# A two-layer feature-interaction kernel, unrolled, with four-field blocks and plain fp32 contraction in layer 1

## The edit

All four tiles are unrolled. `emb` gets two halves, so a look-up no longer reads a copied index nor waits for the tile before. Each of the 128 rows holds a block of four fields, and its six pairs are formed from four selected rows, `xs` (three in SBUF, one in PSUM); 34 left-over pairs have a matmul of their own. Products are not split: `main` is six fp32 matmuls and one for the left-over pairs. `e_diag` has two buffers instead of four, `gram_sb` two halves, `gram` is taken two groups at a time, and layer 2 of a tile runs in three bursts of 13 matmuls. The diff, cut:

```diff
-                        pool.wait_ge(emb_lo_done, tile * PARTS + (p + 1))
-                        nc.gpsimd.tensor_copy(idx[:, p * PF:(p + 1) * PF], ...).then_inc(idx_ready, 1)
...
+            for t in range(TILES):
                 for p in range(PARTS):
+                    if t >= 1:
+                        pool.wait_ge(looked_up[p], 16 * PF * t)
+                    if t >= 2:
+                        pool.wait_ge(emb_lo_done, PARTS * (t - 2) + p + 1)
                     for f in range(p * PF, (p + 1) * PF):
                         pool.indirect_dma_start(
-                            emb[:, f * D:(f + 1) * D], None, tables[f],
+                            emb[:, t % 2, f * D:(f + 1) * D], None, tables[f],
...
+            def select(c, i):              # PE: two of the four fields
...
+                for a in range(2):
+                    k = 2 * i + a
+                    mm = nc.tensor.matmul(sel_ps[i][:, a, :], sel_r[:, k * P:(k + 1) * P],
+                                          samples(c % COLS * CB, CB), start=True, stop=True)
+            def main(c, i):
+                pe.wait_ge(mult_done[i], c + 1)
...
+                for a in range(SEG):       # SEG = 3, i = 0, 1
+                    k = SEG * i + a
+                    mm = nc.tensor.matmul(x1_ps[:, :], w0_sb[:, k, :], prod[:, ring(c, i), a, :],
+                                          start=(k == 0), stop=False)
-                        nc.tensor.matmul(x1_ps[:, :], w0_hi[:, k, :], hi, start=(k == 0), stop=False)
-                        nc.tensor.matmul(x1_ps[:, :], w0_hi[:, k, :], lo, start=False, stop=False)
-                        mm = nc.tensor.matmul(x1_ps[:, :], w0_lo[:, k, :], hi, start=False, stop=False)
...
+            def turn_x1(c):
+                pe.wait_ge(x1_taken, c + 1)
+                pe.wait_ge(rows_taken, min(c + 2, N))
...
+            def gram(c, i):
...
+                if c > 0 or i > 0:
+                    pe.wait_ge(g_taken, 2 * c + i)
+                for a in range(2):         # each: the three fp32r matmuls of before
...
+            for s in range(N):             # PE's program, N = 16 columns
+                more = s + 1 < N
+                turning = s % COLS == COLS - 1
+                if turning:
+                    main(s, 0)
+                if more:
+                    select(s + 1, 0)
+                    select(s + 1, 1)
+                if not turning:
+                    main(s, 0)
+                if s > 0:
+                    gram(s - 1, 0)
+                main(s, 1)
+                if more:
+                    select_left(s + 1)
+                main_left(s)
+                if s > 0:
+                    gram(s - 1, 1)
+                if more:
+                    emb_rows(s + 1)
+                if s % COLS == COLS - 2 and s + 2 < N:
+                    turn_emb(s // COLS + 1)
+                if s in BURST_OF:          # s = 5, 7, 8, 9, 11 to 15
...
+                    layer2(t, z_ps, b * BF, (b + 1) * BF)
+                turn_x1(s)
+            for m in range(2):
+                tower1(m)
+            gram(N - 1, 0)
+            gram(N - 1, 1)
+            for m in range(2, 4):
+                tower1(m)
+            layer2(last, z_last_ps, 0, F)
...
+            def products(c):               # DVE
...
+                multiply(o[:, 0:2, :], x[:, 1:3, :], spread(x[:, 0, :], 2))
+                multiply(o[:, 2, :], x[:, 2, :], x[:, 1, :]).then_inc(mult_done[0], 1)
+                multiply(prod[:, ring(c, 1), :, :], spread(sel_ps[1][:, 1, :], SEG), x).then_inc(mult_done[1], 1)
-            def products_lo(tile, n):
...
+            def take_fields(c):            # ACT
...
+                copy(xs[:, c % 2, 0:2, :], sel_ps[0][:, :, :]).then_inc(xs_done[0], 1)
+                copy(xs[:, c % 2, 2, :], sel_ps[1][:, 0, :]).then_inc(xs_done[1], 1)
-            def products_hi(tile, n):
```

More of the change, by code:

```diff
@@ L43 @@
 COLS = P // CB
+N = TILES * COLS
 NG, GB = 4, 8
 GF = F + 1
[L46 to L49, removed]
 SPLIT = 2 * F
@@ L52 @@
 PF = F // PARTS
-LAST = STEPS - 1
 E = B - P
 LROWS = 96
[L58 to L90, removed]
@@ L93, in t_uses @@
[L93 to L111, removed]
@@ L114, in count @@
[L114 to L126, removed]
+SLOTS = 4
+SEG = 3
+CHUNKS = 2 * SEG
+DIFFERENCES = ((0, 1, 6, 31), (0, 2, 12, 23), (0, 3, 7, 22))
+TRIPLES = P - 3 * F
@@ new lines, with blocks_of_fields, left_pairs @@
+LEFT = 34
+LEFT_ROWS = LEFT
+PAIRS = ((0, 1), (0, 2), (1, 2), (0, 3), (1, 3), (2, 3))
+BURSTS = 3
+BF = F // BURSTS
+BURST_OF = {5: (0, 0), 7: (0, 1), 8: (0, 2), 9: (1, 0), 11: (1, 1), 12: (1, 2), 13: (2, 0), 14: (2, 1), 15: (2, 2)}
+Z_TAKES = BURSTS + 1
+def blocks_of_fields():
+    blocks = [tuple((i + a) % F for a in base) for base in DIFFERENCES for i in range(F)]
+    return blocks + [(j, j + F // 3, j + 2 * F // 3, j) for j in range(TRIPLES)]
+def left_pairs():
+    pairs = [(i, i) for i in range(TRIPLES, F)]
+    for j in range(TRIPLES, F // 3):
+        t = (j, j + F // 3, j + 2 * F // 3)
+        pairs += [(t[0], t[1]), (t[1], t[2]), (t[2], t[0])]
+    return pairs
@@ new lines, in rows_of_blocks, with place @@
+def rows_of_blocks():
+    blocks, left = blocks_of_fields(), left_pairs()
+    wanted = {}
+    for p, (u, _) in enumerate(left):
+        wanted[p] = u
+    row_of = {}
+    def place(p, seen):
+        for b, block in enumerate(blocks):
+            if wanted[p] in block and b not in seen:
+                seen.add(b)
+                if b not in row_of or place(row_of[b], seen):
+                    row_of[b] = p
+                    return True
+        return False
+    for p in wanted:
+        assert place(p, set())
+    free = [p for p in range(P) if p not in wanted]
+    out = [None] * P
+    for b, block in enumerate(blocks):
+        if b in row_of:
+            p = row_of[b]
+            first = wanted[p]
+            rest = list(block)
+            rest.remove(first)
+            out[p] = (first, *rest)
+        else:
+            out[free.pop()] = block
+    return out, left
@@ L195, in build, with flat @@
-        h2_late = x1_sb[:, 1, 0:2 * P].rearrange("p (k n) -> p k n", n=P)
+        def flat(x, n):
+            return x.rearrange("p a b -> p (a b)")[:, 0:n]
+        n0 = (CHUNKS + 1) * H
+        w0a_sb, w0b_sb = flat(prod[:, 0, :, :], n0), flat(prod[:, 1, :, :], n0)
+        sel_sb = flat(xs[0:SPLIT, 0, :, :], (SLOTS + 1) * P)
+        dense3_sb, wt1d3_sb = xs[0:LROWS, 1, 0, :], xs[0:LROWS, 1, 1, :]
+        wt1_hi, wt1_lo = (wt_split[:, 0, a, :].rearrange("p (k n) -> p k n", n=M1) for a in range(2))
@@ new lines, in build @@
+        wt2_hi, wt2_lo = (wt_split[:, 1, a, :].rearrange("p (k n) -> p k n", n=M2) for a in range(2))
+        z_split = flat(embT, 4 * E).rearrange("p (s k n) -> p s k n", s=2, n=E)
+        z_hi, z_lo = z_split[:, 0, :, :], z_split[:, 1, :, :]
+        h1 = flat(xs[:, 1, :, :], 4 * E).rearrange("p (k n) -> p k n", n=E)
+        h1_hi, h1_lo = h1_split[:, 0, :, :], h1_split[:, 1, :, :]
+        h2 = xs[:, 0, 0:2, 0:E]
+        h1_late = prod[:, 0, 0, :].rearrange("p (k n) -> p k n", n=P)
+        h2_late = prod[:, 0, 1, 0:2 * P].rearrange("p (k n) -> p k n", n=P)
@@ L198, in build @@
         sel_ps = [ps(f"sel_ps{i}", [P, 2, 512]) for i in range(2)]
+        left_ps = sel_ps[0][0:LEFT_ROWS, 0, :]
+        z_ps = sel_ps[0][:, 1, 0:P]
         x1_ps = ps("x1_ps", [P, 512])
         t_ps = ps("t_ps", [P, 512])
[L201 to L206, removed]
+        gram_ps = ps("gram_ps", [P, 2, 512])
         h1_ps = [sel_ps[m // 2][:, m % 2, 0:E] for m in range(M1 // P)]
-        h2_ps = [x1_ps[:, 0:E], sel_ps[0][:, 0, 0:E]]
@@ L230, in build @@
         embT_done = sem("embT_done")
[L231 to L237, removed]
+        sel_done = [sem(f"sel{i}_done") for i in range(2)]
+        left_sel_done = sem("left_sel_done")
+        xs_done = [sem(f"xs{i}_done") for i in range(2)]
+        mult_done = [sem(f"mult{i}_done") for i in range(2)]
+        left_mult_done = sem("left_mult_done")
         main_done = sem("main_done")
         x1_taken = sem("x1_taken")
-        diag_in = [sem(f"diag_in{i}") for i in range(COLS)]
+        xT_full = sem("xT_full")
+        xT_hi_done = sem("xT_hi_done")
+        xT_lo_done = sem("xT_lo_done")
+        rows_full = sem("rows_full")
+        rows_taken = sem("rows_taken")
+        diag_in = [sem(f"diag_in{i}") for i in range(2)]
         g_done = sem("g_done")
@@ L262, in build, with step, ring, freed @@
         y_out = sem("y_out")
+        STEP_A, STEP_B, STEP_LEFT = 1, 2, 3
+        def step(c, which):
+            return 3 * c + which
+        def ring(c, i):
+            return (2 * c + i) % 3
+        def freed(c, i):
+            k = 2 * c + i - 3
+            return None if k < 0 else step(k // 2, STEP_A + k % 2)
+        def takes(t, b):
+            return Z_TAKES * t + b + 2
         block = ctx.enter_context(nc.Block())
@@ L282, in _ @@
```

(284 more changed lines are left out.)

432 lines of the change are left out of this document (114 added, 318 removed).

## The computation

```python
e = jnp.stack([tbl_0[ids[:, 0]], ..., tbl_38[ids[:, 38]]], axis=1)    # (512, 39, 16)
x, outs = e, []
for W in (W0, W1):                                # (128, 39*39), (128, 128*39)
    inter = (x[:, :, None, :] * e[:, None, :, :]).reshape(B, last * F, D)
    x = jnp.einsum('bid,hi->bhd', inter, W)       # (512, 128, 16)
    outs.append(x.sum(axis=-1))
h = jnp.concatenate([*outs, dense_ctx], axis=1)   # (512, 272)
h = jnp.maximum(h @ W_top1 + b_top1, 0.0)         # 512 wide
h = jnp.maximum(h @ W_top2 + b_top2, 0.0)         # 256 wide
y = h @ W_top3
```

## Where the time went without the edit

| | |
|---|---|
| timed runs | 319.84, 319.70, 319.02 us; median 319.7 |
| span of the profiled execution (no other time of it is given) | 317.2 us, mean granted PE clock 0.941 |
| busy: PE, weight loads, DVE, ACT, POOL | 217.7, 185.0, 169.2, 157.9, 171.7 us |
| PE's first 58.5 us | idle but for a few instructions |
| chain that ended last | POOL 40%, PE 29%, issue 17%, ACT 7%, DVE 3%, DMA 2% |

### Its profile

How to read it: one execution, slowest core, us unless ns; L and a number is a source line. 1 busy time by engine, 2 the same in 40 slices (tenths; PEclk the granted TensorE clock), 3 DMA queues, 4 the chain that set the end, 5 groups by cost and what they waited for, 6 DMA issues and landing times.

```text
span 317.2 us, 3944 instructions
## 1 busy us (share of the span) xinstructions
PE 217.7 (69%) x1224; PEld 185.0 (58%) x1224; DVE 169.2 (53%) x198; ACT 157.9 (50%) x245; POOL 171.7 (54%) x169
## 2 busy tenths in 40 slices
PE   0000000588987069999943999999199999969996
PEld 0000000455666057889842878998187899859994
DVE  7910000088785049986723588757269975854300
ACT  1200000535455078973543889256298934789412
POOL 5877777777877778778777877877400000000000
PEclk9999999999599769999985799999789999999999
DMA  7930000001121111011120101111110001020000
GB/s 216 382 95 6 6 7 6 7 6 11 20 28 21 15 18 15 5 25 14 19 27 9 23 5 16 16 25 13 19 20 0 10 10 20 6 33 5 2 0 0
DMA packets 26232, 9.37 MB, mean 30 GB/s; under 512 B 22174, under 2 KB 25310, under 8 KB 26093
## 3 DMA queue, kind: packets, MB, share of 16 engines
q1 hardware_dynamic: 21229, 7.96, 10.4%
q0 software_dynamic: 4992, 1.29, 5.3%
HBM read 6.67 MB, written 0.00 MB: 21 GB/s over the span
## 4 chain that ended last, share of the span: by engine, by line
POOL 40%; PE 29%; issue 17%; ACT 7%; DVE 3%; DMA 2%; POOLq 1%; ACTq 0%; DVEq 0%
POOL emb L324 39%; PE gz_ps L453 8%; ACT gram_sb L578 4%; PE x_ps L421 3%; PE x_ps L422 2%; PE x_ps L423 2%; PE sel_ps L402 2%; DMA emb<-tbl_dram,idx 1%; PE gz_ps L361 1%; PE gz_ps L443 1%; DVE prod L755 1%; PE gz_ps L445 1%; PE gz_ps L444 1%; DVE prod_lo L737 1%; ACT embT L578 1%
## 5 line engine op out<-in xcount | busy, mean ns | idle before, releaser
L324 POOL DMA_INDIRECT emb<-tbl_dram,idx x117 | 128.2, 1096 | 40.2 <-issue 32.6
L737 DVE TENSOR_TENSOR prod_lo<-prod,prod_hi 128x1024 fp32r<-128x1024 f32 x48 | 58.6, 1221 | 26.4 <-ACT prod_hi L578 24.2
L361 PE MATMUL gz_ps<-ident_sb,emb_split 128*78 128x128 f32 x48 | 11.6, 411 | 86.7 <-DVE emb_split L737 86.7
L578 ACT ACTIVATE prod_hi<-prod 128x1024 fp32r<-128x1024 f32 x64 | 60.5, 946 | 17.4 <-DVE prod L755 16.6
L755 DVE TENSOR_TENSOR prod<-sel_ps,base_sb 128x1024 f32<-128x1024 f32 x48 | 58.4, 1219 | 15.5 <-PE sel_ps L402 14.5
L361 PEld LDWEIGHTS gz_ps<-ident_sb,emb_split 128*78 128x78 f32 x48 | 8.2, 180 | 88.2 <-issue 87.1
L324 POOL DMA_INDIRECT emb<-tbl_dram,ids_sb x39 | 40.5, 1038 | 14.3 <-issue 11.6
L421 PE MATMUL x_ps<-prod_hi,w_hi 128*128 128x512 f32 x96 | 41.1, 428 | 4.6 <-DVE prod_lo L737 2.6
L578 ACT ACTIVATE gram_sb<-gz_ps 128x320 f32<-128x320 f32 x64 | 42.6, 774 | 2.6 <-PE gz_ps L445 2.6
L737 DVE TENSOR_TENSOR emb_split<-emb,emb_split 128x208 f32<-128x208 f32 x12 | 4.2, 374 | 71.9 <-ACT emb_split L578 71.9
L422 PE MATMUL x_ps<-prod_lo,w_hi 128*128 128x512 f32 x96 | 39.5, 411 | 0.0
(11 more groups left out here) (89 smaller groups left out, 288.0 us busy)
## 6 DMA issues: line engine op xcount, KB each, us to landing
w_sb<-w_dram SPq DMA_DIRECT2D x1, 2496.0 KB
e_diag<-e_rows SPq DMA_DIRECT2D x128, 19.5 KB, 2.0
emb<-tbl_dram,idx POOLq DMA_INDIRECT x117
wt_sb<-wt_dram SPq DMA_DIRECT2D x2, 512.0 KB, 12.6
emb<-tbl_dram,ids_sb POOLq DMA_INDIRECT x39
prod<-w0a_dram SPq DMA_DIRECT2D x1, 448.0 KB
prod<-w0b_dram SPq DMA_DIRECT2D x1, 448.0 KB
prod<-sel_dram SPq DMA_DIRECT2D x1, 312.0 KB
```

The costliest lines, as they stand in the source:

```text
L324: pool.indirect_dma_start(emb[:, f * D:(f + 1) * D], None, tables[f], bass.IndirectOffsetOnAxis(ap=rows_of[:, f:f + 1], axis=0),).then_inc ...
L361: mm = nc.tensor.transpose(emb_ps(q)[0:SPLIT, k * P:(k + 1) * P], emb_split[:, :, 4 * q + k], ident_sb[:, :])
L578: return nc.scalar.activation(o, i, ACT.Copy)
L737: return nc.vector.tensor_tensor(o, whole, hi, ALU.subtract)
```

## A guess before measuring

Look-ups and then PE set the end before; afterwards PE alone would hold the fourth turning near 218 us. Adding 88 + 13 = 101 us gives 319, and 2.5 for timed runs about 322 us, range 313 to 333.

## On the chip

Change in run time: +0.74%.

The changed kernel takes 322.73 us (median of 8 runs, 320.42 to 325.60) against 319.77 us of the kernel before (8 runs, 318.92 to 321.59). Medians are of all runs, but ratios leave out the executions more than 1.5% above their kernel's fastest (here 325.32 and 325.60 us). The ratio is 1.0074, with an interval of 1.0039 to 1.0109: slower by 0.7%. The profiled execution took 322.79 us, its span 321.0 us, at a mean granted clock of 0.963.

What follows compares the result with a forecast made beforehand.

Steps and rivals of the forecast that it cites:

- The look-ups stop holding PE: GpSimd's look-ups: PE's fourth turning of embeddings, at 228.86 us before, would no longer be held by their last landing.
- 214 was estimated: Landing of the fourth tile's last look-up: near 214 us, where it was 227.9 before.
- The cause: Look-ups: quicker than 1,096 ns, as index copies go and low-part subtractions become shorter products; undisturbed ones take 0.94 us.
- A plain fp32 matmul of 512 columns at 0.89 us: PE, layer 1's contraction: plain fp32 matmuls cost about 0.89 us per 512 columns, against 0.23 for fp32r.
- The fourth turning near 218, held by PE and no longer by look-ups: PE's turning of the fourth tile's embeddings: near 218 us, counting PE's steps from the second tile's landing.
- 2 to 3 were said: PE's hand-over stalls where a tile is turned: 2 to 3 us.
- Five layer-2 bursts behind that turning, where one tile's matmuls lay, 5.9 us more: PE behind the fourth turning: five layer-2 bursts of 13 matmuls, 14.8 us, replace one tile's 8.9, adding 5.9.
- 101 us from the turning to the end, 319 in all, 322 timed: PE's end stretch: 88 + 13 = 101 us after turning near 218; timed runs lie 2.5 above the 319 span.
- Slower because the contraction is dearer: Layer 1 on PE: 4.4 to 6.2 us per column, net +1.1 after selection; slower overall at chance 0.55.

## Review

### Why the time came out as it did

A "turning" is the step in which PE transposes a tile's embeddings, the first that needs the tile's look-ups. The main cause: the plain fp32 contraction gives PE about 20 us more work from the second tile's turning on, and in the rewritten schedule nearly all of that is added to the time. A column's contraction is seven plain fp32 matmuls at 0.86 us, 6.0 in all, instead of 19 fp32r ones at 0.23, 4.4 in all. Over the 13 columns that follow this is about 21 us. PE's busy time rose by 19.7 us in the rewritten kernel, against the same kernel with 19 fp32r matmuls a column and no low parts (177.9 to 197.6), and by 20.8 us when the contraction alone was put into the kernel before (179.3 to 200.1). The second rise is too small by the clock: 12.7 us of the busy time before were at a granted clock of 0.5, and only 3.6 us after. By the matmul rows shown in the last section, 45% of busy time at that clock is lost, so at one clock I estimate rises of 21 and 25 us; what makes the second larger wasn't traced.

What became of the work differs. In the kernel before, PE stood idle for 24.2 us in that stretch, 16.7 of it for look-ups; the contraction filled most of this (5.2 idle us remained), so the stretch grew by only 1.8 us. It also began 6.3 us sooner, as the look-ups ran quicker without the subtractions of the low parts, and the kernel got faster: 314.7 us, a ratio of 0.987. In the rewritten kernel PE's idle time is nearly the same with the dear contraction as with the cheap matmuls, 15.9 and 16.7 us: it is hand-overs between engines inside coarse steps, which more PE work doesn't fill. There the contraction costs nearly its full price, 322.7 against 303.2 us.

So the 3 us of loss are a sum of two large terms: the rest of the rewrite, with the splitting of products gone, is worth about 17 us (303.2 against 319.8), and the dearer matmuls take 19.5 back. How much of the 17 us belongs to the rewritten schedule and how much to the missing splitting work is open, as a rewritten kernel that makes true high and low parts was not run. With the plain contraction in both schedules, the new one is the slower by 8 us: 322.7 against 314.7.

Point by point:

- *The look-ups stop holding PE.* Right for PE's waits: the last look-up landed near 207 us, where 214 was estimated, a miss of 7 us that did no harm, as PE came to the turning ten us later. With every look-up of the last three tiles left out, no wait at a turning got shorter and the median was 322.0 us, though three of twelve runs took only 317.2 to 317.7, which is unexplained; with two thirds of them out, the kernel before fell to 287.6. The cause was right too: the look-ups' mean fell from 1,096 to 947 ns when only the contraction and its splitting were changed. The Trainium skill, page "SBUF — State Buffer", section "Who interferes with whom", says that a DVE instruction with two SBUF inputs contends with a GpSimd instruction that reads SBUF; the trace agrees: look-ups beside the low-part subtractions took 1,378 ns in the mean, and 946 with VectorE idle.
- *A plain fp32 matmul of 512 columns at 0.89 us.* Nearly right, 0.86, 3.7 times the 0.23 of an fp32r one. The Trainium skill, page "FP8 and Floating Point Precision", section "TensorE Precision Notes", has true FP32 as four passes through the array; the measured 3.7 is near that.
- *The fourth turning near 218, held by PE and no longer by look-ups.* Right: 217.6, after hand-over waits of 2.55 us a turning where 2 to 3 were said.
- *Five layer-2 bursts behind that turning, where one tile's matmuls lay, 5.9 us more.* Right as to where the matmuls lie, and the sum rightly counts them there. It isn't a price of the change, though: once PE is the limit, work behind the turning is work less ahead of it. With two of these bursts moved ahead, the turning came at 224.3 instead of 217.6 us, and the kernel took 4.7 us more, since the bursts had covered hand-overs.
- *101 us from the turning to the end, 319 in all, 322 timed.* 103.4, 321.0 and 322.7. Being within 1 us is luck in part: the profiled run misses by -0.4 us at the turning, +2.4 behind it and -0.7 between span and timed run, which partly cancel. The sum has no term for the clock; behind the fourth turning 6.8 us passed at a granted clock of 0.5, where the kernel before had 3.8.
- *Slower because the contraction is dearer.* Right for this rewrite, but the prediction didn't see that in the old schedule the same contraction would have been a gain. The contraction alone in the old schedule ends 8 us before the full change, from the same second turning at 107.4 us. By the profiles these 8 us are 10.7 us more of PE's idle time (15.9 against 5.2), plus about 6 us lost to the lower clock (an estimate: 45% of 16.2 - 3.6 us), less about 8 us of work saved. The saving fits the three selection matmuls a column that the rewrite spares: 13 times 0.7 us, 9 in all. This is read from the traces and not isolated by a run; the one run that bears on it is the two moved bursts, which added 3.7 us of hand-over waits and 4.7 us of time.

### What to carry to other kernels

Price an engine's extra work by the idle time it can fill: some 20 us more of PE work cost 1.8 us of stretch where PE waited for look-ups, and nearly all of itself where its waits were hand-overs inside a step. Once an engine is the limit from some point to the end, count the sum of its work and its waits, not which side of a landmark a piece of work lies on; and before a filler is moved, ask which wait it covers.

### What the runs showed of the hardware

The same wait cost more in one run than in another. Before the tower's first layer PE waits 3.42 us both in the changed kernel and in the one with 19 fp32r matmuls. Behind it the fp32r matmuls of 384 columns start every 0.32 us in the changed kernel, until 292.3 us, and every 0.175 us in the other. The granted clock is 0.50 and 1.00 in these stretches, the two levels of 1.2 and 2.4 GHz. The changed kernel's timeline, then the other's:

```profile
289.32 0.66 PE L374 MATMUL sel_ps<-dense_r,wt1d_r 96*128 96x384 f32 x1 [3.42 <-DVE embT L597]
289.78 0.52 PE L376 MATMUL sel_ps<-embT,wt_split 128*128 128x384 f32 x1
290.10 0.52 PE L377 MATMUL sel_ps<-embT,wt_split 128*128 128x384 f32 x1
```

```profile
270.40 0.41 PE L375 MATMUL sel_ps<-dense_r,wt1d_r 96*128 96x384 f32 x1 [3.42 <-DVE embT L598]
270.65 0.34 PE L377 MATMUL sel_ps<-embT,wt_split 128*128 128x384 f32 x1
270.83 0.34 PE L378 MATMUL sel_ps<-embT,wt_split 128*128 128x384 f32 x1
```

So a pause of that length doesn't by itself decide the clock, and a shorter one was followed by the lower level too: in the changed kernel PE's wait of 2.55 us before the fourth turning, with 0.50 from 217.5 to 220.9 us. What decides was not tried. The nine starts after the first take 3.0 us in the changed kernel and 1.65 in the other: 1.4 us, or 45%, is lost.

A second reading concerns look-ups, each an indirect DMA that GpSimd issues. In the changed kernel VectorE forms products both from two inputs in SBUF and from one in SBUF and one in PSUM. Of the look-ups of the last three tiles, the 16 that ran mainly beside the first kind took 1.31 us in the mean, the 12 beside the second kind 0.94, as with VectorE idle. One of the slowest, GpSimd's row and then VectorE's:

```profile
181.25 1.72 POOL L273 DMA_INDIRECT emb<-tbl_dram,ids_sb  x1 [0.31 <-issue]
```

```profile
180.92 1.83 DVE L600 TENSOR_TENSOR prod<-xs 128x1024 f32<-128x1024 f32 x2 [1.03 <-ACT xs L471]
```
